# Four graph layers on one core: the matrix of the dense blocks is cleared in steps

### Which function is being tuned?

```python
h = relu(layernorm(x)); x = x + L0(h)   # 2 times: x@W1 + b1, segment_sum((x@W0 + b0)[src], dst), @W2, / std
h = relu(layernorm(x)); x = x + L1(h)   # segment_sum(h[src]@W + b, dst) / degree
h = relu(layernorm(x)); x = x + L2(h)   # 3 graph convolutions, norm dinv[src]*dinv[dst]
h = relu(layernorm(x)); x = x + L3(h)   # relu([h[src],h[dst]]@Wm1)@Wm2 * edge_attr, segment_sum, node network
```

### Which lines change?

The 55 clearing DMAs no longer start with the kernel. ScalarE waits for the indices (`s_edges`, `s_rows`, `s_m`) and issues eight blocks; `node_in` issues one block after every second unit (eleven); and the first two turns of the first pass issue the other 36, one or two behind each `fill`. All are on the same ScalarE queue as before. POOL's first scatter waits for 19 blocks, and its scatter of group 24 for the other 36. The zeros come from `QW`, which gets a fifth row block, instead of a part of `work`. Two small VectorE instructions in the setup add a condition to the test for the dense path.

```diff
@@ -67,7 +67,7 @@
 SETUP_KEYS = SETUP_TURNED + 6 + 1 + 4
 SETUP_PLACES = SETUP_KEYS + 11
 SETUP_ADDR = SETUP_PLACES + 9
-SETUP_DONE = SETUP_ADDR + 7 + 3 + 4 + 2 + 4 + 2
+SETUP_DONE = SETUP_ADDR + 7 + 3 + 4 + 2 + 4 + 2 + 2
 COUNTED = SETUP_DONE + 2
 DEGREES = COUNTED + 4 + 3
 
@@ -89,6 +89,9 @@
 HALVES, UNITS = 2, 2 * TURNS
 UNIT_AT = 4
 UT = 5
+
+
+ZERO_0, ZERO_1, CLEARED = 8, 19, 24
 SLOT_OF = ((0, UNIT_AT), (2, 5))
 PHASES = ("in", "l0a", "l0b", "l1", "l2a", "l2b", "l2c")
 
@@ -133,7 +136,7 @@
         REL = sb("REL", [P, GROUPS * TPG])
         G = sb("G", [P, PLACE, TPG, D + 1])
         IDX = sb("IDX", [P, 2, TPG], I32)
-        QW = sb("QW", [P, 4, D])
+        QW = sb("QW", [P, 5, D])
         work = sb("work", [P, 11720])
         UW, NW = UT * D, UT * P
 
@@ -155,7 +158,7 @@
 
         KB = [work[:, 8840 + k * KW:8840 + (k + 1) * KW] for k in range(2)]
         JUNK = work[:, 5184:5184 + 3 * P // 2].bitcast(BF16)
-        ZERO = work[:, 8176:8176 + ACW // 4].bitcast(U8)
+        ZERO = QW[:, :, :].rearrange("p k f -> p (k f)")[:, 0:ACW // 4].bitcast(U8)
 
         OH = [work[:, k * TPG * WIN:(k + 1) * TPG * WIN].rearrange("p (i w) -> p i w", i=TPG) for k in range(2)]
         ATTR = [work[:, 2048 + k * TPG * D:2048 + (k + 1) * TPG * D] for k in range(2)]
@@ -270,7 +273,7 @@
         f_oh, f_sum, f_acc = (sem(n) for n in ("f_oh", "f_sum", "f_acc"))
         f_rows = [sem(f"f_rows{k}") for k in range(PLACE)]
 
-        s_zero = sem("s_zero")
+        s_zero = [sem(f"s_zero{k}") for k in range(2)]
         s_m = sem("s_m")
         s_key = sem("s_key")
         s_addr = sem("s_addr")
@@ -279,7 +282,6 @@
         s_fill = sem("s_fill")
         s_scat = [sem(f"s_scat{k}") for k in range(FLY)]
         s_fast = sem("s_fast")
-        s_zmem = sem("s_zmem")
 
         d_ld = [sem(f"d_ld{m}") for m in range(AC)]
         d_mm = sem("d_mm")
@@ -649,9 +651,11 @@
             def first_aggregation():
 
                 pool.wait_ge(S["tab"], 16 * done(S, "tab", 0))
-                pool.wait_ge(s_zero, 16 * DB)
+                pool.wait_ge(s_zero[0], 16 * ZERO_1)
                 upto = 0
                 for s in range(DT):
+                    if s == CLEARED * TPG:
+                        pool.wait_ge(s_zero[1], 16 * (DB - ZERO_1))
                     if s % TPG == 0:
                         pool.wait_ge(s_fill, s // TPG + 1)
                     scatter(s // TPG, s % TPG)
@@ -713,10 +717,15 @@
             act.sem_inc(z_rel, 2)
             act.wait_ge(s_const, 11)
 
-            act.wait_ge(s_zmem, 1)
-            with act.Fori(0, DB) as d:
-                act.dma_start(amat_rows[bass.ds(d * P, P), :].rearrange("p (m n) -> p m n", m=AC),
-                              ZERO.unsqueeze(1).to_broadcast([P, AC, ACW])).then_inc(s_zero, 16)
+            def clear_block(d):
+                act.dma_start(amat_rows[d * P:(d + 1) * P, :].rearrange("p (m n) -> p m n", m=AC),
+                              ZERO.unsqueeze(1).to_broadcast([P, AC, ACW])).then_inc(s_zero[d >= ZERO_1], 16)
+
+            act.wait_ge(s_edges, 64)
+            act.wait_ge(s_rows, 64)
+            act.wait_ge(s_m, 32)
+            for d in range(ZERO_0):
+                clear_block(d)
 
             def copy_turned_parts(s, phase, half, u):
 
@@ -866,6 +875,8 @@
                     root(S, 0, v % 2, v // 2)
                     store_rows(S, 0, v % 2, v // 2)
                     first_part(S, 0, v % 2, v // 2)
+                    if v % 2:
+                        clear_block(ZERO_0 + v // 2)
                 second_part(S, 0, 1, TURNS - 1)
 
             def nodes(s, phase):
@@ -887,6 +898,11 @@
                             for _ in range(COUNTS[s]):
                                 if not last or i * 2 * SIDE + e < DG:
                                     fill(i * (2 * SIDE) + e)
+                                if i < 2:
+                                    n = i * (2 * SIDE) + e - LEAD
+                                    for d in range(ZERO_1 + n * (DB - ZERO_1) // (4 * SIDE),
+                                                   ZERO_1 + (n + 1) * (DB - ZERO_1) // (4 * SIDE)):
+                                        clear_block(d)
                                 e += 1
                         for half in range(HALVES):
                             q = s - SLOT_OF[first][half]
@@ -1037,7 +1053,6 @@
             dve.sem_inc(S["pqc"], 1)
             dve.sem_inc(z_h, 2)
             dve.sem_inc(a_acc, 2)
-            dve.memset(work[:, 8176:8176 + ACW // 4], 0.0).then_inc(s_zmem, 1)
             dve.sem_inc(x_acc, 1)
             for s, v in ((e_acc, 2), (f_acc, 2), (d_add, 1), (s_cnt, 2 * TPG)):
                 dve.sem_inc(s, v)
@@ -1172,6 +1187,9 @@
 
             clear_of, on_time = okrow[:, 6:7], okrow[:, 7:8]
             link(dve.tensor_scalar(clear_of, BASE_F[:, DG:DG + 1], float((DB - UT) * WIN), None, ALU.is_ge))
+            link(dve.tensor_tensor(ok, ok, clear_of, ALU.mult))
+
+            link(dve.tensor_scalar(clear_of, BASE_F[:, CLEARED:CLEARED + 1], float(ZERO_1 * WIN), None, ALU.is_lt))
             link(dve.tensor_tensor(ok, ok, clear_of, ALU.mult))
             g1 = DG + SLOTS + UNIT_AT
             link(stt(out=NE_ROW[:, 0:TURNS - 1], in0=IOF[0:1, 0:TURNS - 1], scalar=-float(4 * WIN),
```

### What does the profiler show before the change?

One profiled execution on the slowest core, in us unless ns is written; L12 is line 12 of the kernel. 1 busy time (PEld: TensorE's weight loads), 2 busy tenths in 40 slices (PEclk: granted clock), 3 DMA queues, 4 the chain that ended last, 5 costly groups with the idle time before them and its releaser, 6 DMA issues.

```text
span 9331.5 us, 158512 instructions
## 1 busy us (share of the span) xinstructions
PE 7113.4 (76%) x54589; PEld 5836.1 (63%) x54589; DVE 3107.8 (33%) x5997; ACT 753.9 (8%) x1453; POOL 6427.3 (69%) x6672
## 2 busy tenths in 40 slices
PE   0155555455899989998999899989997777777775
PEld 0144443334688868886888788878885666655663
DVE  1633343333233323332222222223333444444440
ACT  0200000000011100000000000000001111111110
POOL 0377777777577767776777677767775777777770
PEclk9977777777899989999999999999998999999995
DMA  9433333332555555555555555555554444444442
GB/s 360 135 96 103 107 98 100 101 108 84 154 162 162 163 165 160 160 163 166 150 153 151 162 153 151 152 165 159 159 156 120 135 136 135 136 135 136 136 133 59
DMA packets 1010320, 1334.01 MB, mean 143 GB/s; under 512 B 482791, under 2 KB 831177, under 8 KB 1010089
## 3 DMA queue, kind: packets, MB, share of 16 engines
q1 hardware_dynamic: 548120, 849.57, 29.2%
q0 software_dynamic: 212992, 285.22, 13.0%
q10 hardware_dynamic: 248978, 196.70, 6.4%
HBM read 1143.14 MB, written 187.69 MB: 143 GB/s over the span
## 4 chain that ended last, share of the span: by engine, by line
POOL 59%; issue 21%; PE 12%; DMA 3%; ACTq 3%; DVE 2%; ACT 1%; SPq 0%; DVEq 0%; POOLq 0%
POOL G L631 51%; POOL amat L646 8%; PE PS L1825 7%; ACTq L718 2%; PE PS L1745 2%; DMA xres<-work 1%; DMA work<-hturned 1%; DMA table<-work 1%; PE PS L1934 1%; PE PS L1712 1%; PE PS L1935 0%; PE PS L1943 0%; PE PS L1695 0%; DMA amat<-SVAL,ADDR 0%; DMA work<-keys 0%
## 5 line engine op out<-in xcount | busy, mean ns | idle before, releaser
L631 POOL DMA_INDIRECT G<-table,SRC x5792 | 5566.6, 961 | 2065.0 <-issue 1756.4
L1825 PE MATMUL PS<-PARTS,work 128*128 128x288 bf16 (+1 forms) x32340 | 4216.2, 291 | 641.3 <-DMA work<-amat 617.2
L1825 PEld LDWEIGHTS PS<-PARTS,work 128*128 128x128 fp8e4 x32340 | 3213.2, 100 | 1503.2 <-issue 657.0
L1745 PE MATMUL PS<-work,G 128*96 128x128 f32 (+1 forms) x8448 | 1099.7, 287 | 621.5 <-DMA G<-table,SRC 314.8
L1745 PEld LDWEIGHTS PS<-work,G 128*96 128x96 f32 (+1 forms) x8448 | 1024.4, 173 | 676.6 <-issue 505.1
L646 POOL DMA_INDIRECT amat<-SVAL,ADDR x864 | 846.1, 979 | 404.4 <-issue 257.6
L1362 DVE TENSOR_TENSOR AGG<-AGG,PS 96x128 f32 (+1 forms) x724 | 205.8, 284 | 2723.3 <-PE PS L1745 2370.3
L1357 DVE TENSOR_TENSOR work<-PS,REL 128x1024 f32<-128x1024 f32 x724 | 878.6, 1214 | 1.3 <-issue 1.3
L1759 PE MATMUL PS<-work,QW 128*96 128x512 f32 x784 | 422.9, 622 | 321.7 <-DMA G<-table,SRC 319.4
L1554 DVE TENSOR_TENSOR work<-work,PS 128x1024 f32<-128x1024 int32 x196 | 392.9, 2005 | 774.6 <-PE PS L1761 769.6
L1421 DVE TENSOR_SCALAR_CACHE_REDUCE work<-work,KEYC 128x384 bf16<-128x384 f32 x864 | 528.5, 612 | 239.4 <-DVE work L1421 114.2
(11 more groups left out here) (194 smaller groups left out, 2644.0 us busy)
## 6 DMA issues: line engine op xcount, KB each, us to landing
work<-amat SPq DMA_DIRECT2D x2310, 224.0 KB
work<-in_dst_dram SPq DMA_DIRECT2D x196, 512.0 KB, 4.9
G<-table,SRC POOLq DMA_INDIRECT x5792
amat<-work ACTq DMA_DIRECT2D x55, 1568.0 KB, 15.7
work<-in_edge_attr_dram SPq DMA_DIRECT2D x196, 384.0 KB
work<-keys SPq DMA_DIRECT2D x108, 640.0 KB
PARTS<-newparts SPq DMA_DIRECT2D x35, 1008.0 KB, 7.6
newparts<-work ACTq DMA_DIRECT2D x55, 360.0 KB, 3.5
```

The costliest lines, as they stand in the source:

```text
L631: pool.indirect_dma_start(G[:, k, i, 0:D], None, tables[a % 2], bass.IndirectOffsetOnAxis(ap=SRC[:, tile:tile + 1], axis=0)).then_inc(land ...
L1745: last = pe.matmul(PS[0:rows, k, 0:WIN], G[:, place, i, 0:rows], OH[k][:, i, :], start=(i == 0), stop=(i == TPG - 1))
L1825: last = pe.matmul(PS[:, DENSE_B[b], 0:width], AB[m][:, jj * WIN:(jj + 1) * WIN].bitcast(FP8), PARTS[:, j * stride:j * stride + width], st ...
```

### What were the times without the change?

| what | before |
|---|---|
| time, median of 3 runs | 9360.01 us (9353.96 to 9363.44) |
| profiled execution: its own time, its span | 9333.29 us, 9331.5 us |
| busy: PE, DVE, ACT, POOL | 7113.4, 3107.8, 753.9, 6427.3 us |
| chain that ended last, by engine | POOL 59%, issue 21%, PE 12%, DMA 3%, ACTq 3% |
| chain, lines: gathers L631, scatters L646, clearing L718 | 51%, 8%, 2% |
| scatters L646, 864 of them | 846.1 us busy, 979 ns each; idle before them 404.4 us, of which issue 257.6 us |
| gathers L631, 5,792 of them | 5566.6 us busy, 961 ns each |
| clearing L718, 55 DMAs | 1,568 KB each, median 15.7 us from issue to landing |
| index loads `src` and `dst` | 780 KB and 4 KB each, in 32-byte packets |
| DMA and bandwidth, 1500 to 1900 us | 31% busy, 96 GB/s |

### What was expected?

Up to the first scatter the DMA engines were taken as the bound. 135 us sooner at ScalarE's first unit, less 15 (node phase), less 5 (first pass), gave about 115 to 120 us: 9242 us, between 9208 and 9285.

### Faster or slower?

The kernel now needs 1.5% less time.

| what | before | after |
|---|---|---|
| time, median | 9361.73 us (9353.96 to 9371.2, 4 runs) | 9220.9 us (9215.46 to 9227.42, 4 runs) |
| profiled execution: its own time, its span | 9333.29, 9331.5 us | 9227.42, 9225.6 us |
| index casts on VectorE start | 141.24 us | 33.46 us |
| setup's last instruction | 213.0 us | 96.87 us |
| ScalarE's first square of the node phase | 251.56 us | 106.92 us |

The time after is 0.9849 of the time before, with a 95% interval of 0.9832 to 0.9866: about 141 us less, between 125 and 157. The two profiled executions are 106 us apart, but the profiled one of before lies under every timed run of its kernel and the profiled one of after is the longest of its own.

The account below looks back on a forecast made before the run.

Parts of the forecast that it names:

- Index packets: Index loads before the setup: 1,804 packets a microsecond with the queue free against 212 beside the clearing; VectorE starts 103 us sooner.
- Setup and backlog: Before the node phase: setup keeps its length, ScalarE has no backlog, its first node unit comes near 115 us, 135 us sooner.
- Node phase: Node phase: a cleared block ahead of every second table store in the same queue leaves 1.5 us each time, 15 us given back.
- First pass: First two turns of POOL's pass: 36 blocks, 154 us of transfer, spread over some 370 us, allowed 5 us.

### Why was the prediction right?

**The main cause.** The kernel got 141 us faster (125 to 157) because 47 of the 55 clearing DMAs no longer stand in front of ScalarE's first unit of work. ScalarE used to issue clearing until 249 us, and the index loads had to share the DMA engines with it. With only eight blocks there, the first scatter, which everything later waits for, comes at 216.2 us instead of 351.0. With the steps alone, and the first eight blocks started at once, it came at 230.4 us, so the steps carry 120.6 of the 134.8 us. The wait for the indices, on top of the steps, carries the other 14.2 at the first scatter; the timed runs are too coarse to show it. With the wait alone and all 55 blocks behind it, the indices landed just as early and the kernel became 23 us slower, because ScalarE was held by its own issues until 273 us.

**Index packets.** The prediction said that index packets move at about 1,800 a microsecond alone and 212 beside the clearing, and that VectorE would start 103 us sooner. In the changed kernel they moved at 1,700, and VectorE started 107.8 us sooner. The trace before shows why the clearing hurts so much: between 30 and 120 us the queues of the clearing and of the indices moved 19,111 and 19,112 packets, so the engines shared out packets and not bytes, and a queue of 32-byte packets got 0.61 MB beside 33.65. The Trainium skill, in "DMA: Bandwidth & Descriptors" under "Queues, rings and completion order", says that each DMA engine takes turns between the queues that have work for it; these equal counts agree.

**Setup and backlog.** The prediction left the setup as long as it was and put ScalarE's first unit 135 us sooner, by the end of its backlog. The unit's first square came 144.6 us sooner: 107.8 from the indices, 8.4 from a setup that took 63.4 instead of 71.8 us with less clearing beside its loads, and 28.5 because ScalarE and the loads of x were no longer behind (10.1 us instead of 38.6 from the setup's end to the first square); the three terms are rounded. The step was right and its size 10 us short; most of that is the setup. The eight blocks beside the setup's loads still cost it 15.3 us: started at once, and over before the setup began, they left it at 48.1 us.

**Node phase.** The prediction gave back 15 us: 1.5 us for every second table store, which a block ahead of it in the same queue holds up. A pair of units took 9.42 us instead of 7.94, and ten pairs make 15 us. The first unit gained 4 us, since its store no longer met the rest of the clearing (4.0 instead of 8.1 us to the second result), and the phase as a whole became 9.8 us longer. The size held, but not by the working. The prediction took the 3.3 us from a store to the next result for a wait for the store. In the kernel before they were computing: the store had moved all its packets by 268.8 us, and the result at 270.05 us followed straight on the instruction that it needs. A block held the store's packets up by more than 1.5 us (they began 3.2 instead of 0.9 us after its issue), and part of that fell into the slack that the store had; 1.47 us was left, which is luck. Nor does it take the same queue: with the blocks on SyncE's queue a pair took 9.86 us, and a store alone in ScalarE's queue, issued at 143.28 us, moved no packet until 146.4 us, when the block was all but over. The same page of the Trainium skill, under "Issuing engines are not separate DMA queues", says that DMAs run on the same 16 engines whichever engine starts them; this run agrees. Turns packet by packet, as between the clearing and the indices, it does not show, and why is open.

**First pass.** The prediction allowed 5 us for 36 blocks beside POOL's pass. The pass from first to last scatter took 2017.0 and 2013.4 us in two traces, against 2013.5 and 2013.2 before: 0 to 4 us. The DMA engines were 32% busy before and 74% beside the blocks, and POOL issued the same 299 instructions in the same 384 us.

**The sum.** 144.6 less 9.8 less 0 to 4 gives 131 to 135 us, against a predicted 115 to 120; the predicted 9242 us was 21 us above the measured 9220.9. The terms that were short are the first unit (10 us), the node phase (5) and the pass (1 to 5). The measured 141 us holds 131 to 135 within its interval. The two profiled executions differ by 106 us only because in this pair the later passes took 25 us longer after than before; between executions of one kernel they differ by up to 22 us.

### What carries over to other kernels?

A bulk clear or store at the start is not free because nothing computes yet: look at who shares the DMA engines with it (here the index loads' 32-byte packets fell from 1,700 a microsecond to 212) and at what its issuing engine must do next. Put ahead of the first dependent work only what that work needs, and the rest into a later stretch whose DMA share is low and whose pace another engine sets. Here 36 blocks of 1,568 KB went into such a stretch for 0 to 4 us. Removing one of two queues of waiting gains nothing while the other still ends last, so undo each half of such a change alone before crediting either.

### What did the runs show of the hardware that was not expected?

Moving a DMA to another engine's queue did not take it out of the way. With a block of 1,568 KB in SyncE's queue, a table store issued 2.18 us later on ScalarE's queue moved no packet for at least 3.1 us, until the block was all but over; without a block, such a store's packets began 0.9 us after its issue. Two queues with long backlogs, the indices and the clearing, had moved packets one for one. Why they took turns there and not here stays open. And two executions of one kernel differed by 22 us in a stretch of about 6,980 us, with the same gathers at 964 or 960 ns on average, while the first 2,230 us agree within 3 us.
